# Residual rows scattered in stage one and loaded in the second pass, in place of being rebuilt from the normalised rows

**Profile.** The page is one execution under the profiler, slowest core; times in us unless marked ns, Lnnn a source line. Parts: engine busy times, 40 slices in busy tenths (PEclk is TensorE's granted clock), DMA queues, the critical chain, the costliest instruction groups (busy, mean ns, idle before and its releaser), DMA issues.

```text
span 1652.6 us, 35120 instructions
## 1 busy us (share of the span) xinstructions
PE 1525.4 (92%) x9960; PEld 1365.4 (83%) x9960; DVE 1405.0 (85%) x3210; ACT 1314.6 (80%) x2699; POOL 1112.6 (67%) x1167
## 2 busy tenths in 40 slices
PE   4899999999999999999999999469999989999992
PEld 3778888888888888888888888359999988888882
DVE  4799998999999989989998988738777769999994
ACT  3789898898888889889888987737777767877782
POOL 1156677677767767776776775655666656888886
PEclk9999999999999999999999999769999999999996
DMA  3112323322322222222222221259888745666671
GB/s 119 41 52 87 100 83 98 105 81 91 96 84 84 85 85 86 82 96 80 79 91 87 85 78 57 89 196 296 282 283 268 241 150 177 208 210 206 205 218 48
DMA packets 122316, 214.42 MB, mean 130 GB/s; under 512 B 19975, under 2 KB 62730, under 8 KB 122128
## 3 DMA queue, kind: packets, MB, share of 16 engines
q1 hardware_dynamic: 90064, 126.13, 25.6%
q0 software_dynamic: 32064, 86.04, 14.3%
HBM read 116.37 MB, written 99.39 MB: 131 GB/s over the span
## 4 chain that ended last, share of the span: by engine, by line
PE 68%; POOL 9%; DVE 8%; issue 7%; ACT 2%; DVEq 1%; DMA 1%; POOLq 0%; SPq 0%; ACTq 0%
PE PS L1406 49%; PE PS L1586 5%; POOL out L614 5%; PE PS L1602 5%; PE PS L1398 3%; PE PS L1469 2%; POOL d_ys L596 2%; PE PS L1467 2%; PE PS L1567 2%; POOL d_xd L556 1%; DVE h2l L1384 1%; POOL rsw L608 1%; DVE xin L1347 1%; DVE ysh L1347 1%; ACT h2n L730 0%
## 5 line engine op out<-in xcount | busy, mean ns | idle before, releaser
L556 POOL DMA_INDIRECT d_xd<-h2n,ixs x248 | 313.9, 1266 | 191.3 <-DVE h2n L1158 123.3
L1406 PE MATMUL PS<-hTh,wqh 128*128 128x512 f32 x768 | 307.1, 400 | 16.1 <-ACT kk L651 10.9
L1406 PE MATMUL PS<-hTl,wqh 128*128 128x512 f32 x768 | 306.4, 399 | 0.0
L1406 PE MATMUL PS<-hTh,wql 128*128 128x512 f32 x768 | 306.2, 399 | 0.0
L1406 PEld LDWEIGHTS PS<-hTh,wqh 128*128 128x128 f32 x768 | 146.7, 191 | 50.9 <-ACT kk L651 11.8
L1406 PEld LDWEIGHTS PS<-hTh,wql 128*128 128x128 f32 x768 | 146.4, 191 | 34.6
L1406 PEld LDWEIGHTS PS<-hTl,wqh 128*128 128x128 f32 x768 | 146.7, 191 | 33.4
L563 POOL DMA_INDIRECT d_xs<-ysh,ixs x124 | 132.9, 1072 | 43.5 <-issue 43.2
L1406 PE MATMUL PS<-h2h,wgh 128*128 128x512 f32 x256 | 106.7, 417 | 0.0
L1602 PE MATMUL PS<-weh,h2h 128*128 x380 | 106.3, 280 | 0.0
L1602 PE MATMUL PS<-weh,h2l 128*128 x380 | 106.3, 280 | 0.0
(11 more groups left out here) (308 smaller groups left out, 5740.7 us busy)
## 6 DMA issues: line engine op xcount, KB each, us to landing
xin<-in_L_attn_x SPq DMA_DIRECT2D x32, 512.0 KB, 4.3
x<-in_L_attn_x SPq DMA_DIRECT2D x32, 512.0 KB, 3.9
wqh<-d_xd SPq DMA_DIRECT2D x60, 272.0 KB
wql<-d_xd SPq DMA_DIRECT2D x60, 272.0 KB, 3.5
d_xd<-ee SPq DMA_DIRECT2D x18, 272.0 KB, 2.2
wel<-in_L_ffn_w SPq DMA_DIRECT2D x16, 256.0 KB
d_xd<-h2n,ixs POOLq DMA_INDIRECT x248
kk<-d_xs SPq DMA_DIRECT2D x12, 256.0 KB
```

The lines of the kernel that those rows point to most:

```text
L556: g.indirect_dma_start(d_xd[s], bass.IndirectOffsetOnAxis(ap=ixs[:, m % 2, k:k + 1], axis=0), h2n_of(m)[:, j, :], None).then_inc(s_sct, 16)
L1406: ins = mm_(out_ap, l, r, start=(k == 0), stop=(k == len(todo) - 1))
```

**Timings so far.**

- time, median of 3 runs: 1655.05 us (1651.57 to 1655.73)
- profiled execution: its own time, its span: 1654.34 us, 1652.6 us
- PE / DVE / ACT / POOL busy, share of the span: 92% / 85% / 80% / 67%
- chain that ended last, by engine: PE 68%, POOL 9%, DVE 8%, issue 7%
- granted TensorE clock, mean: 0.97
- DMA, mean over the span: 130 GB/s

**Reference program.**

```python
# x: (8, 2048, 256) float32; 16384 tokens, D = 256, 8 experts, top 2
x = x + _layernorm(_L0_attn_ref(_layernorm(x), ...))          # RWKV attention: this x is the residual x1
def _moe_forward(x, ...):
    topw, topi = jax.lax.top_k(softmax(xf @ router_w), 2)
    h = silu(einsum('nd,edf->nef', xf, w1)); ye = einsum('nef,efd->ned', h, w2)
    routed = einsum('ne,ned->nd', combine, ye)                 # combine holds the two weights
    shared = sigmoid(xf @ shared_gate_w) * (silu(gate) * up @ shared_down)
    return routed + shared
x = x + _layernorm(_moe_forward(_layernorm(x), ...))
```

**Patch.**

`x1` gets a second buffer. A chunk's x1 rows are scattered to a new DRAM tensor `d_x1` in second-choice order by four indirect transfers, after `scale_in` and ahead of the shared scatter. The load of x into x1 waits until the scatter of the chunk two before has landed. The row numbers `ixs` have three places instead of two. In the second pass SyncE loads the rows of each block from `d_x1`; `back` and the extra columns' values (`ext`) are gone. The square scratch `sqo` is halved and a few constants move to other room.

```diff
-        x1 = sb("x1", [P, NT, D])
+        x1 = sb("x1", [P, 2, NT, D])
-        ixs = sb("ixs", [P, 2, 2 * NT], U32)
+        ixs = sb("ixs", [P, 3, 2 * NT], U32)
-        ext = sb("ext", [P, 2, NT, NEXT])
...
                 if 0 < i - 3 < NCH:
-                    sp.wait_ge(s_h2, n(i - 3 - 1, NT, NT))
-                    sp.dma_start(x1[:, :, :], x_v[i - 3]).then_inc(s_xr, 16)
+                    if i - 3 >= 2:
+                        sp.wait_ge(s_scx, 16 * NT * (i - 4))
+                    sp.dma_start(x1_of(i - 3), x_v[i - 3]).then_inc(s_xr, 16)
...
+            def load_residual(v):
+                w = NB1 + v
+                if v >= 4:
+                    sp.wait_ge(s_fin, 2 * (v - 3))
+                sp.dma_start(xk[v % 4], d_x1[bass.ds(first_row[w % (LX + 1)], BLK), :].rearrange("(p j) d -> p j d", p=P)
+                             ).then_inc(s_x1l[v % 4], 16)
...
+                if b - LX >= NB1:
+                    load_residual(b - LX - NB1)
...
-                g.tensor_tensor(ext[:, m % 2, :, 0], var[:, 2, :], rstd[:, 2, :], ALU.mult).then_inc(s_ex, 1)
-                g.tensor_copy(ext[:, m % 2, :, 1], nmx[:, m % 4, :]).then_inc(s_ex, 1)
...
-                    g.tensor_copy(h2n_of(m)[:, :, C_EXT:XW], ext[:, m % 2, :, :]).then_inc(s_exc, 1)
...
+            def residual_scatter(m):
+                pool.wait_ge(s_x1, n(m, NT, NT))
+                pool.wait_ge(s_sqh, n(m, NT, NT))
+                pool.wait_ge(s_h2, n(m, NT, NT))
+                pool.wait_ge(s_pl, n(m, NPL, L_IX))
+                for j in range(NT):
+                    g.indirect_dma_start(d_x1, bass.IndirectOffsetOnAxis(ap=ixs[:, m % 3, NT + j:NT + j + 1], axis=0),
+                                         x1_of(m)[:, j, :], None).then_inc(s_scx, 16)
...
                 if 0 < i < NCH:
                     scale_in(i)
+                if on(i - 5):
+                    residual_scatter(i - 5)
                 if on(i - 6):
                     shared_scatter(i - 6)
...
-            def back(v):
-
-                w = NB1 + v
-                if v >= 4:
-                    dve.wait_ge(s_fin, 2 * (v - 3))
-                for j in range(2):
-                    V.tensor_scalar(xk[v % 4][:, j, :], xb[w % NX][:, j, 0:D], xb[w % NX][:, j, C_EXT:C_EXT + 1], xb[w % NX][:, j, C_EXT + 1:C_EXT + 2],
-                                    ALU.mult, ALU.subtract).then_inc(s_back, 1)
-
             def final(v):
-                dve.wait_ge(s_back, 2 * (v + 1))
+                dve.wait_ge(s_x1l[v % 4], 16 * (v // 4 + 1))
```

More of the change, by code:

```diff
@@ L43, in rwkv_moe @@
     C_W, C_POS, C_TOK, C_EXT = D, D + 2, D + 3, D + 4
-    NEXT = XW - C_EXT
     SKIP = 2.0
@@ L52, in rwkv_moe @@
     LT = 6
+    LX = 7
     NPR = 4
@@ L60, in rwkv_moe @@
     d_xs = nc.dram_tensor("d_xs", [E * CAP + BLK, D], F32).ap()
+    d_x1 = nc.dram_tensor("d_x1", [E * CAP + BLK, D], F32).ap()
     d_ys = nc.dram_tensor("d_ys", [E * CAP + BLK, D], F32).ap()
@@ L110, in rwkv_moe @@
         ident = sb("ident", [P, P])
-        lowf = sb("lowf", [P, P])
         lowb = sb("lowb", [P, P], BF16)
@@ L124, in rwkv_moe @@
         sq = sb("sq", [P, 2, NT])
-        sqo = sb("sqo", [P, 2, 2, D], BF16)
+        sqo = sb("sqo", [P, 2, D], BF16)
         var = sb("var", [P, 3, NT])
@@ L160, in rwkv_moe @@
         tail = sb("tail", [P, 2, E], I32)
-        ioti = sb("ioti", [P, NBP], I32)
         iotb = sb("iotb", [P, NBP])
@@ L209, in rwkv_moe @@
         s_nb = [sem(f"s_nb{n}") for n in range(3)]
-        s_ex = sem("s_ex")
-        s_exc = sem("s_exc")
         s_nx = sem("s_nx")
@@ L267, in rwkv_moe @@
         s_zt = sem("s_zt")
+        s_hx = sem("s_hx")
         s_tb = sem("s_tb")
@@ L294, in rwkv_moe @@
         s_rsw = sem("s_rsw")
-        s_back = sem("s_back")
+        s_scx = sem("s_scx")
+        s_x1l = [sem(f"s_x1l{i}") for i in range(4)]
         s_fin = sem("s_fin")
@@ L324, in rwkv_moe @@
         yb = [flat(t)[:, i * 2 * D:(i + 1) * 2 * D].rearrange("p (j d) -> p j d", j=2)
-              for i in range(2) for t in (kk, vv, tr, dl, nx, x1)]
+              for i in range(2) for t in (kk, vv, tr, dl, nx)]
+        x1f = x1[:, :, :, :].rearrange("p k j d -> p (k j d)")
+        yb += [x1f[:, i * 2 * D:(i + 1) * 2 * D].rearrange("p (j d) -> p j d", j=2) for i in range(2)]
         assert len(xb) == NX and len(yb) == NYB
@@ L334, in rwkv_moe @@
         tbf = flat(hf)[:, 0:4 * NBP].rearrange("p (k s b) -> p k s b", k=2, s=2)
+        lowf = hf[:, 0, 0:P]
+        ioti = hf[:, 0, P:P + NBP].bitcast(I32)
         stf = st[:, :, :, :].rearrange("p k a t -> p (k a t)")
@@ L340, in rwkv_moe, with x1_of @@
         bigj = [t[:, 0:E * NJ].rearrange("p (e b) -> p e b", e=E) for t in room]
+        def x1_of(m):
+            return x1[:, m % 2, :, :]
         def h2n_of(m):
@@ L384, in tails @@
                                  ).then_inc(s_tail, 16)
+                sp.dma_start(d_x1[E * CAP:E * CAP + BLK, :].rearrange("(p j) d -> p j d", p=P), zt[:, :, 0:D]
+                             ).then_inc(s_tail, 16)
                 sp.dma_start(d_xs[E * CAP:E * CAP + BLK, :].rearrange("(p j) d -> p j d", p=P), zt[:, :, 0:D]
@@ L403, in tail_2 @@
                 sp.dma_start(d_xd[1][bass.ds(r, BLK), :].rearrange("(p j) d -> p j d", p=P), zt).then_inc(s_tail2, 16)
+                sp.dma_start(d_x1[bass.ds(r, BLK), :].rearrange("(p j) d -> p j d", p=P), zt[:, :, 0:D]).then_inc(s_tail2, 16)
                 sp.dma_start(d_ys[bass.ds(r, BLK), :].rearrange("(p j) d -> p j d", p=P), zt[:, :, 0:D]).then_inc(s_tail4, 16)
             sp.wait_ge(s_wl, NP)
-            sp.dma_start(x1[:, :, :], x_v[0]).then_inc(s_xr, 16)
+            sp.dma_start(x1_of(0), x_v[0]).then_inc(s_xr, 16)
             for i in range(NCH + 4):
@@ L426, in _ @@
             sp.wait_ge(s_sct, 16 * 2 * NT * NCH)
-            sp.wait_ge(s_tail, 16 * (E + 2))
+            sp.wait_ge(s_tail, 16 * (E + 3))
             first_row = {}
@@ L436, in load_block @@
                 r = sp.value_load(tabx[0:1, s, b % NB1:b % NB1 + 1], min_val=0, max_val=E * CAP)
-                first_row[b % (LT + 1)] = r
+                first_row[b % (LX + 1)] = r
                 sp.dma_start(xb[b % NX], d_xd[s][bass.ds(r, BLK), :].rearrange("(p j) d -> p j d", p=P)
@@ L445, in load_result @@
                 rows_in = d_xs if w < NB1 else d_ys
-                sp.dma_start(yb[w % NYB], rows_in[bass.ds(first_row[w % (LT + 1)], BLK), :].rearrange("(p j) d -> p j d", p=P)
+                sp.dma_start(yb[w % NYB], rows_in[bass.ds(first_row[w % (LX + 1)], BLK), :].rearrange("(p j) d -> p j d", p=P)
                              ).then_inc(s_yl[w % NYB], 16)
-            for b in range(NB + LY):
+            def load_residual(v):
[4 more added lines that the diff above has]
+                             ).then_inc(s_x1l[v % 4], 16)
+            for b in range(NB + LX):
                 if b == NB1:
                     sp.wait_ge(s_tab, 5)
-                    sp.wait_ge(s_tail2, 16 * E)
+                    sp.wait_ge(s_tail2, 16 * 2 * E)
                 if b < NB:
@@ L467, in _ @@
                         sp.wait_ge(s_tail4, 16 * (E + 1))
+                        sp.wait_ge(s_scx, 16 * NT * NCH)
                         for k in range(NB1 - NYB, NB1):
@@ L478, in _ @@
             g.memset(ident[:, :], 0.0).then_inc(s_const, 1)
-            g.memset(lowf[:, :], 1.0).then_inc(s_const, 1)
+            g.memset(lowf, 1.0).then_inc(s_const, 1)
             pool.wait_ge(s_const, 2)
@@ L482, in _ @@
                             base=0, pattern=[[-1, P]], channel_multiplier=1).then_inc(s_const, 1)
-            g.affine_select(out=lowf[:, :], in_=lowf[:, :], compare_op=ALU.is_gt, fill=0.0,
+            g.affine_select(out=lowf, in_=lowf, compare_op=ALU.is_gt, fill=0.0,
                             base=0, pattern=[[1, P]], channel_multiplier=-1).then_inc(s_const, 1)
@@ L488, in _ @@
             g.memset(mh4[:, :], -0.5).then_inc(s_const, 1)
-            g.memset(ext[:, :, :, :], 0.0).then_inc(s_const, 1)
+            g.memset(h2n[:, :, C_EXT:XW], 0.0).then_inc(s_const, 1)
             g.memset(oneb[:, :], 1.0).then_inc(s_const, 1)
             g.memset(ones8[:, :], 1.0).then_inc(s_const, 1)
-            g.iota(ioti[:, :], [[1, NBP]], base=0, channel_multiplier=0).then_inc(s_const, 1)
+            g.iota(ioti, [[1, NBP]], base=0, channel_multiplier=0).then_inc(s_const, 1)
             g.iota(toki[:, :], [[P, NT]], base=0, channel_multiplier=1).then_inc(s_const, 1)
@@ L520, in scale_in @@
                     pool.wait_ge(s_nb[2], c - 3)
-                    pool.wait_ge(s_ex, n(c - 4, 2, 2))
                 norm_scale(0, c, mv[:, 0, :, :], nmx[:, c % 4, :])
@@ L540, in scale_h2 @@
                 g.tensor_tensor(nb[:, 2, :], nmx[:, m % 4, :], rstd[:, 2, :], ALU.mult).then_inc(s_nb[2], 1)
-                if m >= 2:
-                    pool.wait_ge(s_exc, m - 1)
```

(54 more changed lines are left out.)

**Effect.** The kernel now needs 2.5% more time.

| | before | after |
|---|---|---|
| time, median of 8 runs each | 1653.67 us | 1693.23 us |
| ratio, 95% interval | | 1.0249 (1.0233 to 1.0265) |
| span of the profiled execution | 1652.6 us | 1693.8 us |
| GpSimd's `rstd` in `scale_o`, the scale of the residual, from the second chunk of stage one to the last (30 periods) | 952.3 us, 31.74 each | 1004.5 us, 33.48 each |
| first expert block's `aTl` (low part of its activations) on VectorE | at 1115.95 us | at 1165.85 us |

The kernel became 2.5% slower. Of the 41.2 us that the span grew, 49.9 stand ahead of the first block, 4.3 in the first pass and 1.8 in the tail; the second pass gave back 14.8.

The account below looks back on a forecast made before the run. TensorE was taken to bound stage one, VectorE the second pass. 1655 - 18 (second pass) + 6 (stage one) + 1 (change of stages) = 1644 us, range 1618 to 1672.

Parts of the forecast that it names:

- What held stage one: Stage one: TensorE was taken to hold it, busy 399.7 of 400 us.
- The failed step: Stage one, GpSimd: four more issues a chunk, 5.0 us against 4.1 us of waiting; cost 0.2 us a chunk, 6 us.
- The way to the other side: Late x load stalls TensorE 1 us in 31 chunks, second pass stays at 3.82 us: 1686 us at worst, 1670 with half.
- The second pass: Second pass over the blocks: 3.57 us a block instead of 3.82, 18 us less, part kept by GpSimd's issues and block loads.
- The change of stages: Between stage one and the block passes: 1 us more.
- the stage-one term: The 6 us that the sum added for stage one, from small VectorE waits of 0.2 us a chunk.

**Why the prediction was wrong.**

**What held stage one: right.** It was said that TensorE held it, busy for 399.7 of 400 us. With the residual scatters left out of the changed kernel TensorE was busy for 400.00 of 400 us again, and a chunk took 31.73 us; before the change it took 31.74.

**The failed step: four more issues a chunk fit into GpSimd's wait.** The prediction set 4 x 1.26 = 5.0 us against a wait of 4.1 us, said that GpSimd's scale for the next residual would come about when VectorE wants it, and put 0.2 us a chunk and 6 us in all for the rest. Stage one lost 52 us over 30 chunks, 1.74 a chunk. The sizes were about right, as the four issues took 5.6 us from start to start (666.70 to 672.34); the place was not. GpSimd's wait stood behind `rstd`, the scale of the residual, and ahead of the eight h2n transfers. The new issues stand between `scale_in`, which waits for VectorE's statistics `mv`, and the next `rstd`, and that stretch lies in a ring: `rstd`, the residual and 16.6 us of work in order on VectorE, `mv`, `scale_in`, issues, `rstd`. Before the change the ring took 27.6 us: 16.9 from the residual's start at 649.50 to `scale_in`, and 10.7 from there to the end of `rstd` at 677.08.

```profile
666.36 1.01 POOL L507 TENSOR_SCALAR var<-mv 128x4 f32<-128x4 f32 x1 [0.53 <-DVE mv L985]
...
676.04 1.04 POOL L530 TENSOR_TENSOR rstd<-var,mhalf 128x4 f32<-128x4 f32 x1
```

```profile
681.13 1.66 DVE L1024 SCALAR_TENSOR_TENSOR x<-PS,rstd,x 128x256 f32<-128x256 f32 x4
```

So it had about 4.1 us to spare in 31.74: `rstd` was ready at 677.08, and the residual that uses it began at 681.13. No list of waits showed this, as nobody waited there. The four issues and some longer operations beside them made the ring 33.5 us, longer than the 31.8 that TensorE needs. GpSimd's wait of 4.1 us could not help, for GpSimd came out of it into a second wait, the one for `mv` (0.53 us before, 0.81 after).

**This is the main cause of the outcome, and shown.** Issues added to the ring between `mv` and `rstd` made the kernel slower. With the same four transfers issued ahead of `scale_in`, so outside the ring's second half, the kernel took 1661.05 us instead of 1693.23, and stage one gave back 32 of its 52 us. Without the scatters it took 1641.49, and all 52 were gone. The 20 us that the scatters cost even outside this ring were not isolated; the trace shows ScalarE, and behind it VectorE and GpSimd, waiting there for the delayed `scale_in`.

**The way to the other side: its total was close by luck, its mechanism was another.** It was said that a late load of x, behind the scatters' landing, might cost up to 1 us in each chunk, and that slow issues of GpSimd might hold the second pass at 3.82 us, 1686 us together. With the load freed from that wait and the four issues kept, fed from a constant tile, the kernel took 1689.01 us instead of 1693.23: the load is worth about 4 us. And the second pass did not stay at its old pace.

**The second pass: right way, a little less.** The forecast was 3.57 us a block and 18 us less, held back by traffic and GpSimd. From its first block to its last it took 256.6 us instead of 271.4, which is 14.8 less: over its 70 steps 3.67 a block instead of 3.88, a drop of 0.21 where 0.25 was forecast. VectorE is no longer full (150.6 of 170 us). GpSimd is not full either (138.4 us busy, 23.4 between issues), so it is not seen as the limit. TensorE now waits for block loads, as waits of the kernel after between 1470 and 1640 us show (engine, line, waited for: us in total, times, longest):

```profile
PEld PS L1587 <- DMA wqh<-d_xd: 7.0, 8, 2.1
...
PEld PS L1587 <- DMA wql<-d_xd: 5.5, 7, 2.6
PE PS L1587 <- DMA wqh<-d_xd: 5.2, 6, 1.9
DVE dl L1378 <- DMA ysh<-d_x: 4.7, 5, 1.8
```

Before, no TensorE wait of that stretch was for a load. The DMA share rose from 0.67 to 0.88 and the rate from 207 to 291 GB/s. That the traffic takes the rest of the gain is read from these rows; no run varied it.

**The change of stages: 1 us was said, 4.3 measured at the start of the first pass.** The four residual issues of the last chunk stand ahead of its shared ones, and the first block's sum waits for the shared rows, here on VectorE before and after the change:

```profile
1123.35 0.88 DVE L1338 SCALAR_TENSOR_TENSOR kk<-PS,wqh,kk 128x256 f32<-128x256 f32 x2 [1.31 <-DMA kk<-d_xs]
...
1175.33 0.88 DVE L1369 SCALAR_TENSOR_TENSOR kk<-PS,wqh,kk 128x256 f32<-128x256 f32 x2 [3.88 <-DMA kk<-d_xs]
```

This wait grew by 2.6 us; the rest of the 4.3 was not traced. With the scatters left out the stretch took 233.7 us, 0.7 more than before, so it comes with the scatters; that it is their place ahead of the shared ones is read from the trace, and no run took that away by itself.

**The sum.** 1655 - 18 + 6 + 1 = 1644 us was forecast. In the terms of the trace it is 1652.6 - 14.8 + 49.9 + 4.3 + 1.8 = 1693.8 us. The 49.9 are the 52.2 of the 30 periods less 0.6 ahead of them and 1.7 between the last of them and the first block. Had the stage-one term been 50 instead of 6, the same sum would have said 1688.

**What to carry to other kernels.**

Before work is put into an engine's idle time, look at which side of which wait that idle time stands: follow the path from the new instruction forward through the other engines until it comes back to the same engine one iteration later, and add it up. The ring here, with 4 us to spare, showed in no list of waits and bound when 5.6 us were added to it. When the added work has no consumer nearby, as a scatter that is read a stage later, look for a place for it outside such a ring, here ahead of the next wait. That place has its own price: here it gave back 32 us of 52, as the moved issues then delayed `scale_in`, for which ScalarE stood idle 4.05 us in the chunk shown.

**What the runs showed of the hardware that was not expected.**

GpSimd's issues in the second pass are not of a fixed length, and more DMA traffic did not make them longer. For the kernel before (1420 to 1600 us) and the kernel after (1470 to 1640 us), the group with the longest issue of the line that scatters the output, and one more; the columns are ns least / median / most:

```profile
L614 POOL DMA_INDIRECT out<-kk,wqh x8: 1388/1657/1927, 1427.6 to 1567.5; - x8
...
L614 POOL DMA_INDIRECT out<-tr,wql x8: 1042/1656/2168, 1458.2 to 1598.2; - x8
```

```profile
L641 POOL DMA_INDIRECT out<-x,wgl x8: 982/1124/1542, 1474.4 to 1608.9; - x8
...
L641 POOL DMA_INDIRECT out<-kk,wqh x8: 980/1269/1423, 1477.6 to 1611.5; - x8
```

At 207 GB/s the longest took 2.17 us, at 291 GB/s 1.54 us. What fell between them, beside other changes, is VectorE's load, from 180.0 of 180 to 150.6 of 170 us, and with it the two `tensor_scalar` operations a block. The Trainium skill, page "SBUF — State Buffer", section "SBUF: two separate sides", states that GpSimd cannot write descriptors while VectorE runs an operation in a two-port mode, and its section "Who interferes with whom" counts `tensor_scalar` among the operations that can enter one. The direction fits these rows; no run here shows it apart from the rest of VectorE's load. Two things speak against it as the whole cause. In stage one of the kernel before, issues of 1.93 and 1.96 us (started at 655.89 and 659.40) fell on VectorE's scans and operations on two tensors, with no `tensor_scalar` among them. And it is open whether these two ran in such a mode at all: they took 0.72 us for 2 x 256 columns, a cast of 512 columns in the same pass 0.41 us.

The Trainium skill, page "Perfetto Trace Analysis", section "GPSIMD Engine Instruction", advises timing GpSimd's instructions from start to start rather than by their own length. The ring after the change, taken by starts, closes: 645.67 (residual) to 662.46 (`scale_in`) to 679.18 us (next residual) is the period of 33.5.
